# Gating in two passes of images, pairs read back behind their own write, and small work moved between engines

### Which function is being tuned?

```python
h = concat([cls, patches @ proj_w.T + proj_b]) + pos          # [64, 37, 192]
u = layernorm(h)
z = causal_conv_of_3_taps(u @ W_lin.T + b_lin) + conv_b        # 576 channels: gates 0, gates 1, v
v = z[2 * 192:] + u
for i in range(2):
    v = v + softmax(xs[i], channels) * (long_conv(filter[i], v) + B[i] * v)
h = h + v + v @ W_out.T + b_out
h = h + tree_ffn(layernorm(h))                                 # 21 nodes, depth 11
```

### What was edited?

- VectorE gates the first six blocks in two passes: images 0 to 41 as soon as the gates of the first twelve tiles are in, images 42 to 63 when the others are; the blocks behind them are gated whole. `late` is 42.
- For the pairs 0 to 3, the read back follows the pair's own write and not the next one's; that of pair 4 stays where it was.
- The sums for the tree's nodes (L1118 to L1124) are made ahead of the turns of the last step's gates.
- The addition for position 0 goes from VectorE to GpSimd, where it stands between the scalings; the turns wait for it.
- The rows of pairs 0 and 2 are added to h by TensorE with the identity and copied by ScalarE, as those of 1, 3, 5 and 7 were; VectorE's addition for pair 0, between two parts of the last walk, goes.

```diff
@@ -203,6 +203,7 @@
         WARM_START, WARM_MOVE = 2, 1
+        EARLY = 6
@@ -243,6 +244,9 @@
         pool_in = sem("pool_in")
+        g_mid = sem("g_mid")
+        part_gated, part_added = sem("part_gated"), sem("part_added")
+        kz_added = sem("kz_added")
         kz_ready = sem("kz_ready")
@@ -422,8 +426,8 @@
-        ACT_ROWS = [1, 3, 5, 7]
-        DVE_ROWS = [0, 2, 4, 6, 8, 9]
+        ACT_ROWS = [0, 1, 2, 3, 5, 7]
+        DVE_ROWS = [4, 6, 8, 9]
@@ -499,8 +503,8 @@
                     write_zero(sp)
-                else:
-                    read_pair(sp, p - 1)
+                if p < SPLIT // 2 - 1:
+                    read_pair(sp, p)
                 if p == 1:
@@ -522,7 +526,7 @@
             sp.wait_ge(g_written[2], 16)
-            from_memory(sp, gate_rows, split, PAIR_IMAGES, 1, g_in)
+            from_memory(sp, gate_rows, split, PAIR_IMAGES, 1, g_mid)
             sp.wait_ge(gate_last, TILES - DVE_SCALES)
@@ -574,12 +578,23 @@
+            def position_0(g, c):
+                n = len(ZCH) * g + c
+                ch, (cols, imgs) = order(g, c), columns(g)
+                m = ZCH[ch][1]
+                pool.wait_ge(tap1_ready, n + 1)
+                pool.wait_ge(kz_ready, min(n + 1, len(ZCH)))
+                dst = zc[0:m, g % 2, ch, 1:cols.stop].rearrange("p (b l) -> p b l", l=PATCHES)[:, :, 0:2]
+                nc.gpsimd.tensor_tensor(dst, dst, kz[0:m, ch, :].unsqueeze(1).broadcast_to([m, imgs, 2]),
+                                        ALU.add).then_inc(kz_added, 1)
             for g in range(len(STEPS)):
-                if STEPS[g][0] < DVE_SCALES:
-                    for t in STEPS[g]:
-                        if g + 3 < len(STEPS) and t == STEPS[g][len(STEPS[g + 3]) - 1]:
-                            rsqrt(g + 3, mv_ready, ve_ready, rstd_ready)
+                for c in range(len(ZCH)):
+                    position_0(g, c)
+                    for t in back(g - 1, c - 1):
+                        if g + 2 < len(STEPS) and t == STEPS[g - 1][len(STEPS[g + 2]) - 1]:
+                            rsqrt(g + 2, mv_ready, ve_ready, rstd_ready)
                         softmax_scale(t)
@@ -722,8 +737,8 @@
                         gelu(k)
-            row_evac(1)
-            row_evac(3)
+            for p in range(4):
+                row_evac(p)
             c_evac(2)
@@ -777,8 +792,6 @@
                 dve.wait_ge(tap1_ready, n + 1)
-                dve.wait_ge(kz_ready, min(n + 1, len(ZCH)))
-                tt(dst[:, :, 0:2], dst[:, :, 0:2], kz[0:m, ch, :].unsqueeze(1).broadcast_to([m, imgs, 2]), ALU.add)
                 nc.vector.scalar_tensor_tensor(dst[:, :, 2:], src[:, :, 0:PATCHES - 2], convw_sb[0:m, ch, 0:1],
@@ -896,19 +909,26 @@
             dve.wait_ge(v_in, 16 * GROUPS * 3)
+            dve.wait_ge(g_mid, 16 * GROUPS)
+            def gating(n, images, mult_sem, add_sem):
+                i, k = divmod(n, NBLK)
+                channels = slice(k * BLK, (k + 1) * BLK)
+                v = V3[:, images, channels]
+                tt(ytmp[n % 2][:, images], y_block(n)[:, images], VG3[:, images, 1 + i, channels], ALU.mult).then_inc(mult_sem, 1)
+                dve.wait_ge(mult_sem, n + 1)
+                tt(vlast[:, images, channels] if i else v, v, ytmp[n % 2][:, images], ALU.add).then_inc(add_sem, 1)
+            late = (SPLIT + 2) // 2 * PAIR_IMAGES
+            for n in range(EARLY):
+                dve.wait_ge(y_ready, n + 1)
+                gating(n, slice(0, late), part_gated, part_added)
             dve.wait_ge(pool_in, 16 * GROUPS)
-            dve.wait_ge(g_in, 16 * GROUPS * 2)
-            n = 0
-            for i in range(ORDERS):
-                for k in range(NBLK):
-                    dve.wait_ge(y_ready, n + 1)
-                    gate = VG3[:, :, 1 + i, k * BLK:(k + 1) * BLK]
-                    v = V3[:, :, k * BLK:(k + 1) * BLK]
-                    y = y_block(n)
-                    tt(ytmp[n % 2], y, gate, ALU.mult).then_inc(gated, 1)
-                    dve.wait_ge(gated, n + 1)
-                    tt(vlast[:, :, k * BLK:(k + 1) * BLK] if i else v, v, ytmp[n % 2], ALU.add).then_inc(v_added, 1)
-                    n += 1
+            dve.wait_ge(g_in, 16 * GROUPS)
+            for n in range(ORDERS * NBLK):
+                dve.wait_ge(y_ready, n + 1)
+                gating(n, slice(late if n < EARLY else 0, IMAGES), gated, v_added)
@@ -986,12 +1006,9 @@
                     walk(k, part)
-            walk(2, 0)
-            walk(2, 1)
-            rows_out(0)
-            walk(2, 2)
-            walk(2, 3)
-            for p in DVE_ROWS[1:]:
+            for part in range(4):
+                walk(2, part)
+            for p in DVE_ROWS:
                 rows_out(p)
@@ -1061,6 +1078,7 @@
                 pe.wait_ge(zc_ready, len(ZCH) * (g + 1))
+                pe.wait_ge(kz_added, len(ZCH) * (g + 1))
                 if t >= 2:
@@ -1072,12 +1090,23 @@
                 pe.wait_ge(zc_ready, len(ZCH) * g + (2 if g == LAST else len(ZCH)))
+                pe.wait_ge(kz_added, len(ZCH) * g + (2 if g == LAST else len(ZCH)))
                 if t >= 2:
                                     ident_sb[0:m, 0:m]).then_inc(v_ready, 1)
+            def node_sums():
+                pe.wait_ge(w_late, 16 * 4)
+                pe.wait_ge(vtok_ready, TILES)
+                for rows, first, at_ in ((128, 0, 0), (D + 1 - 128, 128, 64)):
+                    dst = bank[7][0:rows, at_:at_ + SUMS]
+                    mm(dst, woutT_sb[:, 0, first:first + rows], wlinA_sb[:, ZC:], start=True, stop=False)
+                    ins = mm(dst, woutT_sb[0:64, 1, first:first + rows], wlinB_sb[0:64, ZC:], start=False, stop=True)
+                ins.then_inc(wsum_ready, 1)
@@ -1109,19 +1138,13 @@
                         turn_v(t)
+                    if (g, c) == (LAST, len(ZCH) - 1):
+                        node_sums()
                     for t in at(g + 2, c):
-            pe.wait_ge(w_late, 16 * 4)
-            pe.wait_ge(vtok_ready, TILES)
-            for rows, first, at_ in ((128, 0, 0), (D + 1 - 128, 128, 64)):
-                dst = bank[7][0:rows, at_:at_ + SUMS]
-                mm(dst, woutT_sb[:, 0, first:first + rows], wlinA_sb[:, ZC:], start=True, stop=False)
-                ins = mm(dst, woutT_sb[0:64, 1, first:first + rows], wlinB_sb[0:64, ZC:], start=False, stop=True)
-            ins.then_inc(wsum_ready, 1)
             warm_up(WARM_MOVE, rewarm)
@@ -1136,9 +1159,13 @@
                         pe.wait_ge(gated, n - 7)
+                        if n - 8 < EARLY:
+                            pe.wait_ge(part_gated, n - 7)
                     if i:
                         pe.wait_ge(v_added, k + 1)
+                        if k < EARLY:
+                            pe.wait_ge(part_added, k + 1)
                     for j in range(BLK):
                         d, wide = k * BLK + j, min(2, BLK - j)
```

### What does the profiler show before the change?

How to read it: one execution, slowest core, us unless ns; L and a number is a source line. 1 busy time by engine, 2 the same in 40 slices (tenths; PEclk the granted TensorE clock), 3 DMA queues, 4 the chain that set the end, 5 groups by cost and what they waited for, 6 DMA issues and landing times.

```text
span 191.7 us, 2899 instructions
## 1 busy us (share of the span) xinstructions
PE 169.4 (88%) x924; PEld 135.9 (71%) x924; DVE 126.5 (66%) x380; ACT 79.4 (41%) x221; POOL 49.2 (26%) x76
## 2 busy tenths in 40 slices
PE   7799969999999999998787479999999789969880
PEld 2699836675877577734466367999999478859780
DVE  4274523766688768879998956307999625666940
ACT  2100021248964696464762831000000289997320
POOL 7502020002003371356353670400000003435100
PEclk9999988999999999999999975999999999999999
DMA  6999589987750425627858999870000000000076
GB/s 213 362 391 404 183 180 189 152 189 193 198 198 8 111 92 150 129 69 179 201 129 220 238 231 286 189 122 1 0 3 0 0 2 0 3 0 0 7 179 208
DMA packets 19622, 26.88 MB, mean 140 GB/s; under 512 B 5370, under 2 KB 14562, under 8 KB 19275
## 3 DMA queue, kind: packets, MB, share of 16 engines
q1 hardware_dynamic: 18808, 24.59, 47.3%
q0 software_dynamic: 656, 1.73, 3.5%
q10 hardware_dynamic: 144, 0.39, 0.8%
HBM read 19.39 MB, written 7.31 MB: 139 GB/s over the span
## 4 chain that ended last, share of the span: by engine, by line
PE 43%; DVE 25%; ACT 13%; DMA 9%; issue 5%; SPq 1%; POOL 1%; DVEq 0%; ACTq 0%; POOLq 0%
PE bank L1020 17%; PE bank L1054 13%; DVE zc L737 6%; ACT zc L687 5%; DMA VG<-gate_rows 4%; DMA xbuf<-in_xT 3%; DVE toep_sb L737 3%; DVE zc L777 3%; DVE VG L737 3%; PE bank L1201 3%; DVE nmax L787 2%; DMA gate_rows<-xbuf 2%; DVE zc L782 2%; PE bank L1175 2%; PE bank L1068 1%
## 5 line engine op out<-in xcount | busy, mean ns | idle before, releaser
L1145 PEld LDWEIGHTS bank<-VG,toep_sb 111*111 111x111 f32 x256 | 32.2, 184 | 2.3 <-issue 1.5
L1145 PE MATMUL bank<-VG,toep_sb 111*111 111x128 f32 (+1 forms) x256 | 33.2, 295 | 0.0
L687 ACT COPY zc<-bank 64x144 f32<-64x144 f32 (+1 forms) x54 | 14.1, 262 | 37.4 <-PE bank L1163 36.1
L574 POOL TENSOR_SCALAR stage<-stage,rsum 127x192 f32<-127x192 f32 x24 | 18.0, 764 | 35.0 <-DVE rsum L799 35.0
L1054 PE MATMUL bank<-uTA,wlinA_sb 128*128 128x504 f32 (+5 forms) x50 | 24.7, 577 | 1.2 <-ACT uTB L611 0.7
L626 ACT ACTIVATE zc<-bank,convw_sb 128x504 f32<-128x504 f32 (+5 forms) x25 | 18.1, 733 | 16.6 <-PE bank L1054 16.6
L1054 PE MATMUL bank<-uTB,wlinB_sb 128*128 128x504 f32 (+5 forms) x50 | 24.1, 565 | 0.0
L777 DVE SCALAR_TENSOR_TENSOR zc<-bank,convw_sb,zc 128x490 f32<-128x490 f32 (+3 forms) x25 | 16.9, 677 | 7.5 <-ACT zc L626 7.5
L1020 PEld LDWEIGHTS bank<-wproj_sb,VG 128*127 128x127 f32 x120 | 19.7, 190 | 2.5 <-issue 2.5
L1020 PE MATMUL bank<-wproj_sb,VG 128*127 128x192 f32 x120 | 21.0, 327 | 0.4 <-DVE h L737 0.4
L1020 PE MATMUL bank<-wproj_sb,xbuf 128*127 128x192 f32 x108 | 20.0, 338 | 1.2 <-DMA xbuf<-in_xT 1.2
(11 more groups left out here) (111 smaller groups left out, 273.4 us busy)
## 6 DMA issues: line engine op xcount, KB each, us to landing
VG<-in_xT SPq DMA_DIRECT2D x10, 381.0 KB, 9.5
xbuf<-in_xT SPq DMA_DIRECT2D x8, 381.0 KB, 16.6
token_rows<-stage SPq DMA_DIRECT2D x5, 567.0 KB
VG<-token_rows SPq DMA_DIRECT2D x15, 189.0 KB
toep_sb<-filter_rows SPq DMA_DIRECT2D x3, 660.8 KB
out_rows<-h SPq DMA_DIRECT2D x9, 189.0 KB
toep_sb<-filter_rows SPq DMA_DIRECT2D x3, 327.8 KB
strip_sb<-filter_rows SPq DMA_DIRECT2D x3, 327.8 KB
```

The source lines that it names most:

```text
L574: ins = nc.gpsimd.tensor_scalar(s, s, rsum[:, t, i:i + 1], None, ALU.mult)
L687: nc.scalar.copy(to, src[:, g, :, 1:]).then_inc(vT_copied, 1)
L1145: ins = mm(y_block(n)[:, :, j:j + wide], toep[i][:, d, :], V3[:, :, d:d + wide], start=True, stop=True)
```

### How long did it take before?

| what | before |
|---|---|
| time, median of 3 runs | 192.64 us (192.63 to 194.04) |
| profiled execution: time, span | 193.84 us, 191.7 us |
| busy share of the span: TensorE, its weight load, VectorE, ScalarE, GpSimd | 88%, 71%, 66%, 41%, 26% |
| chain of waits, by engine | PE 43%, DVE 25%, ACT 13%, DMA 9%, issue 5% |
| the long convolution on TensorE | 116.44 to 149.6 us |
| the gating on VectorE | 130.29 to 151.62 us |

### What happened to the run time?

The edit saved 1.5% of the run time.

The kernel after takes 189.39 us (median of 19 runs) where the kernel before, beside it, takes 193.44 us (19 runs). The ratio of the two is 0.9847, 95% interval 0.9817 to 0.9878: 1.5% faster, or 2.4 to 3.5 us. The ratio goes by the fast runs of each kernel alone and the medians by all runs, so the medians lie further apart than the ratio says. The profiled executions have spans of 186.7 and 191.7 us, 5.0 us apart, more than that interval. 1.0 us of these arises before the last embedding ends (at 77.28 us, before at 78.31 us). It is no gain of the change: the first group of four input multiplications, in which nothing is changed, takes 3.61 us in the chain of waits of before and 1.96 us after, and the row of the granted clock on the page of before has an 8 in these slices (24 to 33 us), while the kernel after began its first embedding 0.7 us later (9.81 and not 9.09 us).

What follows compares the result with a forecast made beforehand. TensorE was taken to set the pace to about 80 us and from 116.44 to 149.6 us, VectorE between 80 and 117 us; 192.6 - 2.0 - 0.8 + 0.6 = 190.4, with remaining early start 190.0 us, range 187.6 to 192.4.

Steps and rivals of the forecast that it cites:

- The gating is TensorE's stage: Gating during the convolution: TensorE runs without a gap, so starting early wins only VectorE's lag, about 0.8 us.
- The convolution's start: Between TensorE's last turn and the convolution: node sums leave, reads move earlier; 2 us counted, 1.5 us from VectorE included.
- VectorE's relief: From 80 to 117 us: moving position 0 frees about 2 us of VectorE, 1.5 us on the path.
- moving a read: Transfers before the convolution: reading pair 3 back earlier takes 0.57 MB out of the jam, 2 us at 284 GB/s.
- Position 0 on GpSimd, 1.5 us: Behind 80 us: some eleven of 25 additions at 0.2 us leave VectorE, 1.5 us on the path to the last gates.
- Rows by ScalarE, plus 0.6 us with little back: Rows of pairs 0 and 2: identity multiplications cost TensorE 0.35 us a tile, plus 0.6 us, little back from VectorE.
- an allowance of -0.4 us: Convolution's start: part of the remaining early start, taking the forecast from 190.4 to 190.0 us.
- v landing as late as before: Convolution's start: v still lands at 116.4 us, TensorE waits, low clock loses 1 us, time 193.8 us; slower given 0.09.

### Why was the prediction right about the time, and where its steps were wrong?

**The main cause.** The kernel got 1.5% faster (0.9847, interval 0.9817 to 0.9878) in two places. First, the long convolution, in which TensorE has no gap, starts 2.48 us after the last turn of gates and not 4.22 us (1.74 us). That took two parts of the change together: with the node sums alone put back it was 4.26 us, with the order of the reads alone put back 4.45 us, of which TensorE sat idle 1.84 us for v. The two passes of the gating keep this gain: gated in one pass, the stage behind began 3.32 and not 1.73 us after the convolution. Second, the stores of the rows begin 10.65 us ahead of the end of the last addition and not 5.72 us, so that the span ends 2.88 and not 4.77 us after it, for 0.73 us more work ahead of it (1.16 us net).

**The gating is TensorE's stage: right.** The prediction said that early gating wins only VectorE's lag behind TensorE, about 0.8 us. The convolution took 32.45 us in one pass as in two. From the convolution's end on TensorE to the next stage's first multiplication it fell from 2.24 to 1.73 us, less than forecast: TensorE's own warm-up of 1.7 us stands there (146.29 to 148.01 us in the chain of waits), while VectorE's last block was done 0.1 us before the turn began. In the new kernel the two passes are worth 1.6 us there, because without them the gates, which landed at 127.4 us, 14.4 us behind the convolution's start, set the end; 1.5 us more came behind it in that one execution, at a granted clock of 0.72 over 6 us.

**The convolution's start: right in size, not in its parts.** The prediction counted 2 us for the start, 1.5 us of them from VectorE's relief. It was 1.74 us, and none from there. The prediction did say that v must be in and that moving a read helps by about 2 us. By the two runs with one of them put back (4.26 and 4.45 us, before 4.22 us) the end of the node sums and the landing of v lay within half a microsecond of each other, and each had to move.

**Position 0 on GpSimd, 1.5 us: wrong.** VectorE was 9.9 of 10 us busy, so 2 us taken from it seemed worth 1.5 us. From the last embedding to the last turn it was 33.91 us before and 33.90 us after. At the turn of v some 24 us behind that embedding the move had won 0.3 us: 24.26 us before and 24.25 us with only this addition back on VectorE, 23.92 to 23.94 us in six traces with it on GpSimd. The step took VectorE for the only limit: with it relieved, the chain of waits goes through TensorE from 85.86 to 92.9 us and through GpSimd from 97.78 to 101.12 us. There an addition that was ready at 98.08 us stood behind four scalings until 100.72 us, and TensorE waited 1.20 us for it. The page "TensorE: Matmul & The Clock Gate" of the Trainium skill, in its section "Architectural detail: the array is 16× 32×32, not 1× 128×128", says that GpSimd's queue is strictly first in, first out on each of its cores. By that rule the short addition must wait, and the trace agrees (2.64 us of waiting).

**Rows by ScalarE, plus 0.6 us with little back: wrong in sign.** The cost was right: 0.73 us more between the first turn of vlast and the last addition. The step missed that the row of pair 0, which VectorE used to add at 180.6 us between two parts of a walk, held every store behind it in SP's order. With the rows put back the span went on for 5.03 us after the last addition; with the rows left as they are and only the stores held until the row of pair 4, 6.09 us. By the run with the rows put back, they won 1.4 us net.

**The sum.** Forecast from 192.6 us: -2.0 for the start, -0.8 for the gating's lag, +0.6 for the rows, and an allowance of -0.4 us, 190.0 us. Traced: -1.74, -0.51 and -1.16 us, -3.4 us in all, with the times' interval at -2.4 to -3.5 us. That the time came out as forecast was in part luck: the start won nearly its 2 us without the 1.5 us from VectorE that were counted in it, and the rows, forecast as a cost, won more than the two other terms and the allowance lacked. The way in which it could have been slower, v landing as late as before, was real: in two executions with the reads as in the kernel after TensorE still waited 0.90 and 1.08 us for v. With the order of the reads put back it came in full, in one execution: 1.84 us of waiting, a granted clock of 0.50 until 122 us, and a convolution of 34.24 and not 32.45 us, 1.8 us where the prediction put 1 us. Its 193.8 us for that case do not follow from the terms it names, as 192.6, 1.0 and 0.6 us already make 194.2 us.

**What stays open.** How much of the lower granted clock around the convolution's start belongs to the order of the work was not isolated, and no run had only one part of the change added to the old kernel, or one of the two rows put back. The starts with the node sums and with the reads put back come from one execution each, at a lower mean granted clock than the rest. The times of the single experiments do not separate them from the kernel after; the stretches of their traces do.

### What carries over to other kernels?

Where two waits end within half a microsecond, undoing each alone in the finished change shows that both were needed; by these numbers, moving one alone in the old kernel would have shown next to nothing, which was not run. Follow the stores' issue order to the first result that it waits for: one late row held 1.9 MB, and 0.7 us more work that freed it was repaid almost three times at the end. A short step that others wait for does not belong behind long ones on an engine that takes its work in order, as GpSimd did here (2.64 us of waiting), however idle that engine is on average (29% busy).

### What was not expected of the hardware?

The granted clock falls to 0.50, the 1.2 GHz level, around the last turns, where TensorE does short multiplications with gaps (busy 0.95 of 2 us from 110 to 112 us in the kernel after), and stays there into the convolution for a varying time. Busy time by stretch (length, TensorE, its weight load, VectorE, ScalarE, GpSimd; granted clock, DMA share, GB/s) in the kernel after:

```profile
112.00:114.00 2.00, 2.00 (x5) 0.84 (x5) 0.99 (x4) 0.91 (x4) 0.89 (x1) 0.50 0.93 225
...
116.00:118.00 2.00, 2.00 (x19) 1.95 (x18) 1.65 (x6) 0.00 (x0) 0.58 (x1) 1.00 0.43 140
```

with the order of the reads alone put back:

```profile
120.00:122.00 2.00, 2.00 (x12) 2.00 (x11) 1.97 (x7) 0.00 (x0) 2.00 (x3) 0.50 0.86 229
```

and with the stores held back. In this last execution the clock stood at 1.00 from 106 to 124 us, though TensorE was busy only 0.95 and 1.01 of 2 us from 108 to 112 us; it had fallen earlier, to 0.51 from 102 to 104 us, behind 2 us in which TensorE was busy 0.87 us:

```profile
112.00:114.00 2.00, 1.10 (x7) 0.71 (x7) 0.98 (x4) 0.91 (x4) 0.94 (x1) 1.00 0.85 203
```

The same convolution took 32.45, 34.24 and 31.87 us in these three. That is 2.4 us between executions of kernels that do not differ in it, as much as the lower end of what the change won.
